# VectorE's norm and gate work behind a pair's second maxima and key rotation, and the routing exponential ahead of the first exponentials

## Chip, cores and metric

The kernel runs on the 8 cores of one Trainium2 chip. Each core computes two of the sixteen sequences and nothing is exchanged between cores. The metric is the device time of the slowest core, in microseconds (us).

## What is computed

A transformer layer in three parts, with D = 128, 512 tokens a sequence, 16 heads of 64, and 8 experts of which 2 are taken:

```python
x = x + 0.5 * moe(layernorm(x), Wr, Wi, Wo)      # routed experts
x = x + attention(layernorm(x), W_qkv, W_o)      # rotary on 32 of 64 dims, causal
x = x + 0.5 * moe(layernorm(x), Wr, Wi, Wo)
# moe: probs = softmax(xf @ Wr); top 2 of 8; sum over the two of
#      p_k * (xf @ Wi[e_k]) @ Wo[e_k]
# attention: softmax(causal(Q K^T) / sqrt(64)) V, then @ W_o
```

## The kernel before

Every engine runs an order that is written out by hand; semaphores are the only link between them. The product of the two expert matrices is formed once (M). Products that need full precision are done in three passes over a high and a low part (`split_product`, and in `scores` the passes hi-hi, hi-lo, lo-hi). The low part of queries and keys, `qk_lo`, is computed by GpSimd (`low_qk`, L1261), which also multiplies and adds up the rotated queries and keys (`sum_rotated`, L1248 and L1252), adds up the experts (`add_up`, L1274 to L1284) and takes the root of the variance (`norm_rstd`, L1239).

Attention goes in pairs of heads, eight pairs for each of the two batches (b = 0, 1) of a core. A pair has three units of query tiles, `UNITS = [[3], [2, 0], [1]]`, each for two heads. For a unit TensorE computes scores, VectorE adds the mask and takes the row maxima (`maxima`, L1083), ScalarE takes the exponentials (`exps`, L743), TensorE turns them (`turn_probs`, L515), ScalarE copies them to SBUF (`copy_pt`, L755), and at last TensorE weighs the values (`weigh_values`, L532). Units lie in five banks of PSUM that are used in turn: `scores` waits at L489 for the copy of the unit five back. For the third scores of a pair that is the first unit's first head of the same pair; for the first scores of the next pair the second unit's first head.

TensorE's order in a pair (L624 on) is: scores 0, turn of the pair before, query projection two pairs ahead, scores 1, key projection, weighing of values of the pair before, turn 0, `spread_den` (L543, turns the inverse denominators), scores 2, turn 1 (first head, then second), extras. Extras (table EXTRAS) are pieces of other parts of the layer: values of the next batch (V), expert products (Y1 of the next batch, Y2 of the batch before), output projection (O), the transposes of normed tokens (T, T1, T2; `turn`, L401) and router logits (L1, L2).

ScalarE's order (L815 on) is: copy of the last unit of the pair before, high part of the next queries and keys, exponentials 0, routing exponential (`route_exps`, L692, table ROUTE_EXP), exponentials 1, copy of unit 0, copy of the spread denominators, exponentials 2, copy of unit 1.

VectorE's order (L1189 on) is: maxima 0, place a, query rotation (`rotate`, L1042 and L1043), extras, place b, maxima 1, key rotation, places c and d, maxima 2, `normalise` (L1108), extras, place e, `invert` (L1093, L1096), place f, late extras. What stands at a place is in the table VECTOR: S is `norm_stats` (L895 to L905), A is `norm_apply` (xn, L912), G is `rank_experts`, P is `gates` (L962 to L983). GpSimd walks the same table for the roots that belong to S.

Place b holds four jobs: A2 of the batch before at pair 1 (batch 1 only), P1 of the next batch at pair 2 (batch 0 only), S of the next batch at pair 5 (batch 0 only) and P2 of the batch before at pair 5 (batch 1 only). The routing exponential runs at pair 2 of batch 0 and at pair 5 of batch 1.

```python
VECTOR = {
    (1, 'b'): [('A2', -1)],
    (2, 'b'): [('P1', 1)],
    (5, 'b'): [('P2', -1), ('S', 1)],
...
ROUTE_EXP = {
    (2, 'mid'): [('L1', 1)],
    (5, 'mid'): [('L2', -1)],
```

Of the kernel before, what the change touches and what calls it, by code (L numbers as in the profile page):

```python
# [104 lines left out]
def jobs(table, p, slot, first, last):  # L105
    return [u for u in table.get((p, slot), ()) if not (first and u[1] < 0) and not (last and u[1] > 0)]
# [78 lines left out]
def build(nc, x, w_qkv, w_o, w_r, w_i, w_out, cos_q, sin_q, cos_k, sin_k, ident_d, rank_d, mask_d, out):  # L185
    outer = ExitStack()
    with outer:
# [23 lines left out]
        with ExitStack() as st:  # L211
# [132 lines left out]
            def unit_no(pair, u, a):  # L344
                return pair * 6 + 2 * u + a
# [11 lines left out]
            def pair_no(b, shift, p):  # L357
                return (b + shift) * NPAIR + p
# [8 lines left out]
            with nc.Block() as block:  # L367
# [302 lines left out]
                def _(act):  # L670
# [64 lines left out]
                    def exps(b, p, u):  # L735

                        pair = pair_no(b, 0, p)
                        for a in range(2):

                            act.wait_ge(max_done, unit_no(pair, u, a) + 1)  # L740
                            for i in UNITS[u]:
                                cols = slice(PROB_AT[i], PROB_AT[i] + (i + 1) * P)
                                ex = act.activation(probs[:, a, cols], probs[:, a, cols], ACT.Exp, scale=-1.0,  # L743
                                                    bias=negmax[:, a, i:i + 1], accum_out=den[:, p % 2, i, a:a + 1])
                            ex.then_inc(exp_done, 1)
# [13 lines left out]
                    def high_qk(b, sh, p):  # L759

                        k, r = pair_no(b, sh, p), pair_no(b, sh, p) % 3

                        act.wait_ge(qk_sum, 2 * k + 2)
                        if k > 1:

                            act.wait_ge(scores_ready, unit_no(k - 2, 2, 1) + 1)
                        act.activation(qk_hi[:, k % 2, :, :], rot[:, r, 0:3:2, :], ACT.Copy).then_inc(parts_high, 1)  # L767
# [9 lines left out]
                    def route_exps(b, p, place, first, last):  # L777
                        for unit, sh in jobs(ROUTE_EXP, p, place, first, last):
                            route_exp(unit[1:], b, sh)
# [35 lines left out]
                    def body(b, first, last):  # L815
                        for p in range(NPAIR):
                            sh, pp = before(p)
                            nsh, pn = after(p, 1)
                            started = not (first and p == 0)

                            nsh, pn = after(p, 1)
                            more = not (last and nsh)
                            if started:
                                copy_pt(b, sh, pp, 2)
                                if more:
                                    high_qk(b, nsh, pn)
                            exps(b, p, 0)
                            route_exps(b, p, "mid", first, last)
                            run(extras(p, "mid", first, last), b, first)
                            exps(b, p, 1)  # L830
                            if not started:
                                high_qk(b, nsh, pn)
                            copy_pt(b, 0, p, 0)
                            if started:
                                copy_r(b, sh, pp, first and p == 1)
                            run(extras(p, "post", first, last), b, first)
                            exps(b, p, 2)
                            copy_pt(b, 0, p, 1, (0,))
                            run(extras(p, "end", first, last), b, first)
                            copy_pt(b, 0, p, 1, (1,))  # L840
                            run(extras(p, "late", first, last), b, first)
# [16 lines left out]
                def _(dve):  # L858
# [178 lines left out]
                    def rotate(b, sh, p, n):  # L1037

                        r = pair_no(b, sh, p) % 3
                        o = bank_of("K" if n else "Q", b, sh, p)  # L1040
                        swap = [(i + ROPE // 2) % ROPE for i in range(ROPE)]
                        dve.tensor_tensor(rot[:, r, n, :], o, tables[:, n, :], ALU.mult)  # L1042
                        dve.stream_shuffle(rot[:, r, n + 1, :], o, mask=swap).then_inc(shared_read_dve, 1)  # L1043
# [107 lines left out]
                    def own(b, p, place, first, last):  # L1151

                        for unit, sh in jobs(VECTOR, p, place, first, last):
                            {"S": norm_stats, "A": norm_apply, "G": rank_experts, "P": gates}[unit[0]](unit[1:], b, sh)
# [34 lines left out]
                    def body(b, first, last):  # L1189
                        for p in range(NPAIR):  # L1190
                            sh, pp = before(p)
                            nsh, pn = after(p, 2)
                            started, more = not (first and p == 0), not (last and nsh)

                            maxima(b, p, 0)
                            own(b, p, "a", first, last)
                            if not started:
                                rotate(0, 0, 1, 0)
                            elif more:
                                rotate(b, nsh, pn, 0)  # L1200
                            run(extras(p, "mid", first, last), b)
                            own(b, p, "b", first, last)
                            maxima(b, p, 1)
                            if started and more:
                                rotate(b, nsh, pn, 2)
                            own(b, p, "c", first, last)
                            own(b, p, "d", first, last)
                            maxima(b, p, 2)
                            run(extras(p, "post", first, last), b)
                            if started:  # L1210
                                normalise(b, sh, pp, first)
                            run(extras(p, "end", first, last), b)
                            own(b, p, "e", first, last)
                            invert(b, 0, p)
                            if not started:
                                rotate(b, nsh, pn, 0)
                                rotate(b, nsh, pn, 2)
                            own(b, p, "f", first, last)
                            run(extras(p, "late", first, last), b)
# [13 lines left out]
                def _(pool):  # L1233
# [76 lines left out]
                    def roots(b, p, places, first, last):  # L1310

                        for place in places:
                            for unit, sh in jobs(VECTOR, p, place, first, last):
                                if unit[0] == "S":
                                    norm_rstd(unit[1:], b, sh)
# [35 lines left out]
                    def body(b, first, last):  # L1351
                        for p in range(NPAIR):
                            started = not (first and p == 0)
                            nsh, pn = after(p, 2)
                            more = not (last and nsh)
                            sh1, p1 = after(p, 1)
                            roots(b, p, "a", first, last)
                            if started and not (last and sh1):
                                low_qk(b, sh1, p1)
                            if not started:  # L1360
                                sum_rotated(0, 0, 1, 0)
                                low_qk(0, 0, 1)
                            elif more:
                                sum_rotated(b, nsh, pn, 0)
                            run(extras(p, "mid", first, last), b)
                            roots(b, p, "b", first, last)
                            if started and more:
                                sum_rotated(b, nsh, pn, 2)
                            roots(b, p, "cd", first, last)
                            for slot in ("post", "end"):  # L1370
                                run(extras(p, slot, first, last), b)
                            if not started:
                                sum_rotated(b, nsh, pn, 0)
                                sum_rotated(b, nsh, pn, 2)
                            run(extras(p, "late", first, last), b, last and p == NPAIR - 1)
                            roots(b, p, "ef", first, last)
# [95 lines left out]
```

## Time and profile before

| | us |
|---|---|
| three runs | 286.30, 286.86, 286.93; median 286.86 |
| the profiled execution | 285.9 |
| its span on the slowest core (core 1) | 284.1 |
| spans of all cores | 282.1 to 284.1 |
| mean granted TensorE clock, all cores | 0.920 to 0.934 |
| TensorE busy | 243.2 (86%) |
| VectorE busy | 194.2 (68%) |
| ScalarE busy | 172.3 (61%) |
| GpSimd busy | 160.6 (57%) |

The clock is given as a share of full speed: 1.00 is the upper level of 2.4 GHz, 0.50 the lower of 1.2 GHz. Times are counted from the first instruction. A timeline row gives start and duration, the engine (PE is TensorE, DVE VectorE, ACT ScalarE, POOL GpSimd, PEld the weight load), the line of the kernel, the operation with output and inputs, and in brackets how long the engine had been idle before it and what ended that. An instruction that is held up while it runs shows as a long one, not as idle time in front of it.

### The profile page before, as it was taken

What the parts mean: (1) busy time and instruction counts of PE and PEld (TensorE: products, weight loads), DVE (VectorE), ACT (ScalarE), POOL (GpSimd) and SP (SyncE); (2) the same over time, 40 slices, a digit from 0 to 9 for tenths busy, and PEclk for the clock granted to TensorE, in tenths of its full rate; (3) what the DMA queues carried; (4) which work ended last, traced back from release to release, by engine and by line L of the source; (5) the groups of instructions that cost most, each with busy time, mean ns of one, the idle gap of its engine ahead of it and who ended that gap; (6) DMA issues with size and microseconds to landing.
All of it is one profiled execution on the core that took longest, in us unless ns stands there. A gap on an engine that the chain in (4) does not pass through costs nothing.

```text
span 284.1 us, 4715 instructions; the slowest of 8 cores (282.1 to 284.1 us)
## 1 busy us (share of the span) xinstructions
PE 243.2 (86%) x1525; PEld 174.8 (62%) x1525; DVE 194.2 (68%) x625; ACT 172.3 (61%) x503; POOL 160.6 (57%) x139
## 2 busy tenths in 40 slices
PE   8995385889949999969999996598999949999990
PEld 6884133757546777646767673465778636776870
DVE  1895754575977686987684659676695975652596
ACT  1383035459655858475878871878877467692623
POOL 3074763279553979992855818346847543304375
PEclk9999857699977999986999999599999989999996
DMA  6980000000000000000000000000000000000001
GB/s 155 249 286 2 0 0 1 0 2 0 1 1 2 0 0 2 2 2 0 0 2 0 0 5 0 0 2 0 2 1 2 0 1 2 0 1 2 0 18 57
DMA packets 4328, 5.71 MB, mean 20 GB/s; under 512 B 592, under 2 KB 2896, under 8 KB 4176
## 3 DMA queue, kind: packets, MB, share of 16 engines
q1 hardware_dynamic: 3744, 5.22, 6.6%
q8 instruction: 12, 0.20, 0.3%
q10 hardware_dynamic: 560, 0.20, 0.3%
q14 instruction: 12, 0.10, 0.1%
HBM read 4.89 MB, written 0.52 MB: 19 GB/s over the span
## 4 chain that ended last, share of the span: by engine, by line
PE 64%; DVE 14%; ACT 11%; issue 5%; POOL 5%; DVEq 0%; POOLq 0%; ACTq 0%
PE banks L501 13%; PE banks L515 12%; PE banks L532 9%; ACT probs L743 6%; PE banks L563 5%; PE banks L388 4%; PE banks L381 4%; PE banks L382 3%; PE banks L383 3%; DVE probs L1083 3%; PE banks L469 2%; ACT probsT L755 2%; POOL W_lo L1325 2%; DVE xn L912 2%; PE banks L470 2%
## 5 line engine op out<-in xcount | busy, mean ns | idle before, releaser
L743 ACT ACTIVATE probs<-probs,negmax 128x512 f32<-128x512 f32 (+3 forms) x128 | 70.4, 553 | 37.6 <-DVE negmax L1083 37.6
L1083 DVE CUSTOM_DVE_ANT_0 probs<-banks,causal 128x512 f32<-128x512 f32 (+3 forms) x128 | 56.3, 487 | 44.7 <-PE banks L501 44.4
L755 ACT ACTIVATE probsT<-banks 128x512 f32<-128x512 f32 (+3 forms) x128 | 47.3, 430 | 30.4 <-PE banks L515 30.2
L1261 POOL TENSOR_TENSOR qk_lo<-rot,qk_hi 128x1024 fp32r<-128x1024 f32 x15 | 35.7, 2383 | 46.7 <-ACT qk_hi L767 46.5
L515 PE MATMUL banks<-ident,probs 128*128 128x128 f32 x320 | 50.6, 298 | 0.0
L1248 POOL TENSOR_TENSOR rot<-rot,tables 128x512 f32<-128x512 f32 x30 | 38.4, 1281 | 18.4 <-DVE rot L1043 17.5
L515 PEld LDWEIGHTS banks<-ident,probs 128*128 128x128 f32 x320 | 38.2, 151 | 12.8 <-issue 10.1
L1252 POOL TENSOR_TENSOR rot<-rot 128x512 f32<-128x512 f32 x30 | 38.7, 1291 | 2.4
L501 PE MATMUL banks<-qk_hi 64*128 64x512 f32 (+3 forms) x120 | 24.1, 396 | 17.2 <-ACT probsT L755 17.1
L532 PE MATMUL banks<-probsT,V 128*64 128x512 f32 (+3 forms) x256 | 38.0, 439 | 0.1
L532 PEld LDWEIGHTS banks<-probsT,V 128*64 128x64 f32 x256 | 17.0, 136 | 22.4 <-issue 19.6
L501 PEld LDWEIGHTS banks<-qk_hi 64*128 64x128 f32 x120 | 11.6, 189 | 29.7 <-ACT probsT L755 23.0
L743 ACT ACTIVATION_READ_ACCUMULATOR probs<-probs,negmax 128x1 f32 x128 | 24.2, 189 | 0.0
L1042 DVE TENSOR_TENSOR rot<-banks,tables 128x512 f32<-128x512 f32 x30 | 20.6, 688 | 2.8 <-PE banks L473 2.8
L1043 DVE STREAM_SHUFFLE rot<-banks 128x512 f32<-128x512 f32 x30 | 22.2, 740 | 0.0
L388 PE MATMUL banks<-zeros 128*128 128x512 f32 x69 | 20.0, 440 | 1.3 <-POOL zeros L1330 1.3
L1274 POOL TENSOR_TENSOR Z<-Z 128x512 f32<-128x512 f32 x8 | 10.5, 1318 | 18.8 <-DVE Z L999 17.2
L501 PE MATMUL banks<-qk_hi,qk_lo 64*128 64x512 f32 (+3 forms) x120 | 20.2, 330 | 0.0
L501 PE MATMUL banks<-qk_lo,qk_hi 64*128 64x512 f32 (+3 forms) x120 | 20.1, 329 | 0.0
L469 PE MATMUL banks<-xT_hi,W_hi 128*128 128x512 f32 x32 | 15.9, 498 | 1.7 <-issue 1.5
L388 PEld LDWEIGHTS banks<-zeros 128*128 128x128 f32 x69 | 14.3, 215 | 4.5 <-POOL zeros L1330 1.3
L1239 POOL TENSOR_TENSOR rstd<-var_eps,minus_half 128x4 f32<-128x4 f32 x6 | 6.1, 1022 | 19.2 <-DVE var_eps L905 19.1
(108 smaller groups left out, 450.9 us busy)
## 6 DMA issues: line engine op xcount, KB each, us to landing
wn<-in_L_attn_W_qkv_dram SPq DMA_DIRECT2D x1, 1024.0 KB, 8.6
probsT<-in_L_ffn_Wi_dram SPq DMA_DIRECT2D x2, 256.0 KB, 4.3
probsT<-in_L_ffn_Wo_dram SPq DMA_DIRECT2D x2, 256.0 KB, 5.6
wn<-in_L_attn_W_qkv_dram SPq DMA_DIRECT2D x1, 512.0 KB, 10.7
WoT<-in_L_attn_W_o_dram SPq DMA_DIRECT2D x1, 512.0 KB, 10.7
tables<-in_cos_q_dram SPq DMA_DIRECT2D x1, 256.0 KB, 8.4
tables<-in_sin_q_dram SPq DMA_DIRECT2D x1, 256.0 KB, 8.8
tables<-in_cos_k_dram SPq DMA_DIRECT2D x1, 256.0 KB, 9.1
```

Of the source, the lines that this page charges most:

```text
L388: pe.matmul(o, zeros[:, 0:P], zeros[:, :], start=True, stop=True)
L469: pe.matmul(o, W_hi[:, w, cols], xT_hi[""][:, :], start=True, stop=False)
L501: mm = pe.matmul(unit_bank(pair, u, a)[:, at:at + n], left, right, start=(i == UNITS[u][0] and n_ == 0), stop=ends, skip_group_check=True)
L515: mm = pe.transpose(unit_bank(pair, u, a)[:, to:to + P], probs[:, a, at:at + P], ident[:, :])
L532: mm = pe.matmul(banks[a * DK:(a + 1) * DK, O_BANK, j * P:S], V[:, j, hd * DK:(hd + 1) * DK], probsT[:, a, j, j * P:S], start=(j == 0), st ...
L743: ex = act.activation(probs[:, a, cols], probs[:, a, cols], ACT.Exp, scale=-1.0, bias=negmax[:, a, i:i + 1], accum_out=den[:, p % 2, i, a: ...
L755: cp = act.activation(probsT[:, a, 0:i + 1, i * P:(i + 1) * P], of.rearrange("p (j c) -> p j c", c=P), ACT.Copy)
L1043: dve.stream_shuffle(rot[:, r, n + 1, :], o, mask=swap).then_inc(shared_read_dve, 1)
L1083: mx = dve.tensor_tensor_reduce(probs[:, a, cols], unit_bank(pair, u, a)[:, at:at + (i + 1) * P], causal[:, S - (i + 1) * P:S], -1.0, 3e38 ...
L1248: pool.tensor_tensor(rot[:, r, n + 1, :], rot[:, r, n + 1, :], tables[:, n + 1, :], ALU.mult).then_inc(sin_done, 1)
L1252: pool.tensor_tensor(rot[:, r, n, :], rot[:, r, n, :], rot[:, r, n + 1, :], ALU.add).then_inc(qk_sum, 1)
L1261: pool.tensor_tensor(qk_lo[:, k % 2, :, :], rot[:, r, 0:3:2, :], qk_hi[:, k % 2, :, :].bitcast(F32), ALU.subtract).then_inc(parts_low, 1)
```

## The change

On VectorE the jobs of place b move behind maxima 1 and the key rotation; they stand there in front of place c and maxima 2. On GpSimd the root that belongs to S moves in the same way behind the product and sum of the key rotation. On ScalarE the routing exponential goes from behind the first exponentials to in front of them. Nothing else is touched: same instructions, same tables.

```diff
@@ scalar body
+                            route_exps(b, p, "mid", first, last)
                             exps(b, p, 0)
-                            route_exps(b, p, "mid", first, last)
                             run(extras(p, "mid", first, last), b, first)
                             exps(b, p, 1)
@@ vector body
                             run(extras(p, "mid", first, last), b)
-                            own(b, p, "b", first, last)
                             maxima(b, p, 1)
                             if started and more:
                                 rotate(b, nsh, pn, 2)
+                            own(b, p, "b", first, last)
                             own(b, p, "c", first, last)
                             own(b, p, "d", first, last)
                             maxima(b, p, 2)
@@ gpsimd body
                             run(extras(p, "mid", first, last), b)
-                            roots(b, p, "b", first, last)
                             if started and more:
                                 sum_rotated(b, nsh, pn, 2)
-                            roots(b, p, "cd", first, last)
+                            roots(b, p, "bcd", first, last)
```

## Rows read from the trace of the kernel before

**Rows 1.** The page: busy time of each engine.
```profile
PE 243.2 (86%) x1525; PEld 174.8 (62%) x1525; DVE 194.2 (68%) x625; ACT 172.3 (61%) x503; POOL 160.6 (57%) x139
```

**Rows 2.** Windows: stretch, length, busy PE, PEld, DVE, ACT, POOL, clock, DMA share, GB/s.
```profile
133.00:175.10 42.10, 42.08 (x304) 29.83 (x303) 28.75 (x93) 31.30 (x89) 26.35 (x18) 1.00 0.00 1
185.00:227.00 42.00, 40.62 (x307) 28.79 (x306) 31.75 (x98) 30.98 (x91) 26.29 (x18) 1.00 0.00 1
```

**Rows 3.** Timeline of VectorE, 76 to 85 us.
```profile
77.08 1.23 DVE L971 TENSOR_TENSOR taken<-rank,rank_table 128x32 f32<-128x32 f32 x1
...
78.63 1.07 DVE L983 TENSOR_TENSOR gate<-chosen,inv_total 128x32 f32<-128x32 f32 x1
79.63 0.54 DVE L1083 CUSTOM_DVE_ANT_0 probs<-banks,causal 128x384 f32<-128x384 f32 x1
...
84.08 0.42 DVE L1083 CUSTOM_DVE_ANT_0 probs<-banks,causal 128x256 f32<-128x256 f32 x1 [1.74 <-PE banks L501]
```

**Rows 4.** Timeline of GpSimd, 76 to 84 us.
```profile
78.33 1.32 POOL L1252 TENSOR_TENSOR rot<-rot 128x512 f32<-128x512 f32 x1
82.48 1.27 POOL L1248 TENSOR_TENSOR rot<-rot,tables 128x512 f32<-128x512 f32 x1 [2.83 <-DVE rot L1043]
```

**Rows 5.** Timelines of TensorE and then ScalarE, 78 to 89 us.
```profile
78.82 0.60 PE L543 MATMUL banks<-ident,inv_wide 128*128 128x128 f32 x4
83.03 0.58 PE L501 MATMUL banks<-qk_hi 64*128 64x256 f32 x2 [3.62 <-ACT probsT L755]
88.43 0.52 PE L501 MATMUL banks<-qk_hi 64*128 64x512 f32 x2
...
85.55 1.17 ACT L755 ACTIVATE probsT<-banks 128x384 f32<-128x384 f32 x4
```

**Rows 6.** Timelines of TensorE, third scores: core 1's second, then core 2's two.
```profile
125.03 0.39 PE L501 MATMUL banks<-qk_hi 64*128 64x256 f32 x2 [1.93 <-ACT probsT L755]
...
82.49 0.39 PE L501 MATMUL banks<-qk_hi 64*128 64x256 f32 x2 [3.88 <-ACT probsT L755]
123.60 0.39 PE L501 MATMUL banks<-qk_hi 64*128 64x256 f32 x2 [1.91 <-ACT probsT L755]
```

**Rows 7.** Timelines of GpSimd, VectorE and TensorE, 124 to 130 us.
```profile
124.35 1.02 POOL L1239 TENSOR_TENSOR rstd<-var_eps,minus_half 128x4 f32<-128x4 f32 x1
...
126.81 1.27 POOL L1252 TENSOR_TENSOR rot<-rot 128x512 f32<-128x512 f32 x1
...
126.97 1.95 DVE L912 TENSOR_SCALAR xn<-X,meanvar,rstd 128x128 f32<-128x128 f32 x4
...
128.30 1.15 PE L401 MATMUL banks<-ident,xn 128*128 128x128 f32 x4 [1.16 <-DVE xn L912]
```

**Rows 8.** Timelines of VectorE, GpSimd and TensorE, 172 to 186 us.
```profile
172.14 5.31 DVE L912 TENSOR_SCALAR xn<-X,meanvar,rstd 128x128 f32<-128x128 f32 x4
...
180.22 1.27 POOL L1248 TENSOR_TENSOR rot<-rot,tables 128x512 f32<-128x512 f32 x1 [3.11 <-DVE rot L1043]
...
180.78 0.58 PE L501 MATMUL banks<-qk_hi 64*128 64x256 f32 x2 [5.64 <-ACT probsT L755]
...
185.15 0.60 PE L401 MATMUL banks<-ident,xn 128*128 128x128 f32 x4
```

**Rows 9.** Timelines of TensorE and VectorE, 231 to 236 us.
```profile
231.69 0.45 PE L501 MATMUL banks<-qk_hi 64*128 64x256 f32 x2 [3.89 <-ACT probsT L755]
...
235.52 0.50 PE L501 MATMUL banks<-qk_hi 64*128 64x512 f32 x2
...
232.60 0.42 DVE L1083 CUSTOM_DVE_ANT_0 probs<-banks,causal 128x256 f32<-128x256 f32 x1 [1.60 <-PE banks L501]
```

**Rows 10.** Windows around three waits of TensorE, columns as in rows 2.
```profile
126.30:128.20 1.90, 0.84 (x4) 0.44 (x3) 1.90 (x5) 1.90 (x8) 1.70 (x2) 0.50 0.00 0
180.80:183.90 3.10, 3.10 (x13) 2.49 (x14) 1.84 (x7) 2.50 (x8) 1.96 (x2) 0.50 0.00 0
193.60:197.00 3.40, 2.03 (x18) 1.67 (x20) 2.15 (x7) 3.18 (x11) 2.74 (x3) 1.00 0.00 0
```

## Prediction

> **What bounds the kernel now.** I read the page first, then the two long windows, then the timelines around every entry of VECTOR at place b. TensorE is the busiest engine, 86% of the span, with VectorE next at 68% [rows 1]. Between 133.0 and 175.1 us it is busy for 42.08 of 42.10 us, between 185.0 and 227.0 for 40.62 of 42.00, at full clock [rows 2]. In such stretches nothing but TensorE's own work sets the time, and a microsecond won ahead of them is kept. The time that can be won lies where TensorE stands still, and those places are few and alike: it waits in front of the third scores, `scores(b, p, 2)`, for a copy by ScalarE that stands behind the second exponentials, which wait for VectorE's second maxima, which stand behind norm or gate work. Place b is taken four times: gates of the next batch (batch 0, pair 2, about 76 us), statistics (batch 0, pair 5, 119 us), norm (batch 1, pair 1, 172 us), gates (batch 1, pair 5, 224 us). I take them in turn. The rest of the edit is small: the routing exponential in front of the first exponentials delays those by its own 0.2 us, while the second ones wait on VectorE in both cases, and it is ready long before the gates now ask for it. I cost it at nothing; uncovered it would be 0.2 us twice.
>
> **Site 1, gates at 76 us.** The gates' small operations run from 76.1 to 79.7; two of them last 1.23 and 1.07 us though they write 32 elements a partition, and only then do the second maxima start, at 79.63 [rows 3]. Each of the two ends where an instruction of GpSimd ends: its rotation product ends when the sum starts, at 78.3, and the sum ends at 79.65 [rows 4]. A third one, 0.91 us, ends with the low parts at 77.0. So an operation here costs up to one GpSimd instruction, some 1.3 us. TensorE has finished `spread_den` at 79.4, waits 3.62 us and starts the third scores at 83.03; the next pair's first scores start at 88.43 [rows 5].
> After the change the second maxima follow the query rotation at 75.8 and take 1.4 us, as now (79.63 to 81.0), the key rotation 1.3 us to 78.4, and the gates come after it. The second exponentials run from about 76.5 to 78.5, the copy ends at 79.0, and the third scores start at 79.4, right behind `spread_den`: the 3.6 us of waiting are gone. What is late next is the third maxima, now behind the gates. GpSimd has its key product and sum earlier too, since the key rotation moved up by 2.8 us or more: its instructions then lie without a gap until 82.4 (79.65 plus two of 1.3 and their gaps). The gates start at 78.4 and can be held by each of them, but not past the last one: they end at 82.4. Third maxima at 82.4 instead of 84.08 [rows 3]; from there to the end of unit 1's first copy took 2.1 us (84.08 to 86.15, half of the four copies from 85.55 on [rows 5]), and the next pair's scores wait for exactly that copy (`pt_copied` of the unit five back). They start at 84.5, TensorE having been free at 83.7. Against 88.43 that is 3.9 us. Part of it is clock: TensorE ran this stretch at half clock after its wait. Not every core pays that in full. From the third scores of site 1 to those of site 2 core 1 takes 42.00 us, core 2 41.11 [rows 6]: 0.9 us less, at equal work. So the gain is 3.0 on a core with the shorter slow stretch and 3.9 on the profiled one. As the slowest core counts, I take **3.6**. If the gates slip through with one GpSimd instruction less it is up to 0.8 more, because TensorE is busy until 83.7.
>
> **Site 2, statistics at 119 us.** The third scores move from 125.03 to about 123.1. But the transposes of xn come before the next first scores, and they wait for `rstd`. GpSimd computes it now at 124.35 and then starts the key product and sum, 126.81 plus 1.27 being the end [rows 7]. The change puts `norm_rstd` behind these two (`roots(b, p, "bcd")`): 2.7 us later, ending at 128.1, since GpSimd is without a pause there. What covers this today is that VectorE's first xn, started at 126.97, is held until GpSimd's sum ends anyway: the four take 1.95 us and the transposes start at 128.30 [rows 7]. Afterwards they start within 0.2 us of that. So 1.9 us are won before the transposes and lost in front of them: **0**. Without that hold this move would cost up to 1.3 us. The wait in front of the transposes is 3.2 us in one piece instead of 1.9 and 1.2, and the clock had fallen already [rows 10], so I leave 0.7 us to either side.
>
> **Site 3, norm at 172 us.** The four xn take 5.31 us, because three are held by a GpSimd instruction each (the low parts to 174.5, product, sum to 177.1); TensorE waits 5.64 us and starts the third scores at 180.78 [rows 8]. Afterwards: maxima 172.1 to 173.5, key rotation to 174.8, third scores at 175.4. The xn start at 174.8, and GpSimd now has its key product and sum there as well, from 177.2 to 179.8 instead of 180.22 to 182.8 [rows 8]. Four xn meet four ends (175.8, 177.1, 178.5, 179.8): third maxima at 180.0 instead of 181.8 (1.05 us behind the third scores, as from 83.03 to 84.08 [rows 3, 5]). The transposes of xn for batch 0's second norm need the bank that ScalarE frees behind the third exponentials and one copy, 2.6 us after those maxima (2.1 as at site 1, and its own copy of 0.5): 182.6 instead of 185.15 [rows 8], 2.55 us. TensorE is free at 179.7, so it waits 2.9 us, and a clock fall in front of this pair hurts, because TensorE has only some 1.4 us of slack until 227 [rows 2]. The slow stretch after the wait now lasted 3.1 us or more at 0.50, all of it busy [rows 10]; half of that time is lost. A wait of 1.37 us in 193.6 to 197.0 did not bring the clock down; the one of 1.93 in front of 125.03 was followed by 0.50 [rows 7, 10]. At 2.9 us I expect the fall in about three of four cases. With it TensorE gains 0.3 to 1.1, without it 2.55. I take **1.1**.
> At this site a rule can be weighed against the row. The Trainium skill, SBUF — State Buffer, section "SBUF: two separate sides", says that VectorE and GpSimd share a port pair under an exclusive lock, taken by whichever starts first and kept for the whole instruction. The rows show its effect for three of the four xn. By the rule all four would be held after the move, as I count them; by the row, with one slipping through, the maxima would come at 178.7 and the gain would be 1.3 us more.
>
> **Site 4, gates at 224 us.** As site 1: third maxima behind gates that end with GpSimd's sum at 230.7 to 230.9, instead of 232.6; next first scores at 233.0 instead of 235.52, **2.55** at full clock [rows 9]. TensorE has one expert product only between, is free at 231.0 and waits 2.0 us instead of 3.89. I put the fall of the clock at even; it would cost 1.1 to 1.6 behind it, so I take **1.8**.
>
> **Sum.** 3.6 + 0 + 1.1 + 1.8 = 6.5 us. In the profiled execution, 285.9 us with its span of 284.1, that leads to 279.4; from the median of the three runs, 286.86, to **280.4 us**. GpSimd could be the brake between sites 1 and 2, where it hardly pauses: by its instructions from the weighing of the first experts on, its chain moves by 3.8 us when TensorE's moves by 3.9, so I subtract nothing.
>
> **Rivals.**
> A, as forecast, gain 5.2 to 7.8, 279.1 to 281.7: 0.55.
> B, the clock stays up at sites 3 and 4, or operations slip between GpSimd's instructions: 3.9 + 0 + 2.55 + 2.55 = 9.0, 277.9 us. For it speaks that waits of 1.9 and 1.4 us left it up for a while [rows 7, 10], against it the slow stretches that followed every longer wait. 0.17.
> C, the shorter slow stretch at site 1 was the rule (3.0), site 2 loses 0.7, sites 3 and 4 give 0.3 and 1.0: 3.6, 283.3 us. 0.17.
> D, the wait merely moves: the third maxima are late by as much as the second were. Each site then gives back all; 286.9. Against it: GpSimd's queue ends 1.7 us earlier than the maxima now start at sites 1, 3 and 4, and nothing holds VectorE past its end. 0.04.
> E, slower: at site 2 GpSimd's root behind the key sum becomes the bound of a whole half batch, 2.7 us late, with a clock fall over the four slow microseconds behind it (2.2 us by [rows 10]), while D holds elsewhere. That is 4.9 us, less what is hidden today (1.3): 290.5 us. It decides from the point where the root ends later than 128.1. Against it: VectorE could not use the root earlier today. 0.05.
> The remaining 0.02 lies above and below these.
>
> **How the numbers follow.** The likeliest is A, 280.4. The range from 277.4 to 283.4 takes in A, B and most of C. About 0.2% (0.6 us) is what can be told from no change here. Faster: A, B, C, so 0.90. Same: most of D, 0.04. Slower: E and what is left, 0.06.
>
> **What would show it.** Right: no wait in front of the third scores at sites 1, 3 and 4; second maxima directly behind the query rotation; the gates' long operations ending at GpSimd's boundaries, up to the sum; transposes at site 2 at an unchanged distance from the root of xn; a wait of 2 to 3 us in front of the transposes of site 3 and in front of the first scores behind site 4. Wrong, if the clock after those waits stays at 1.00 (then 278), if a pair between sites 1 and 2 gets longer because GpSimd is full (then 1 to 3 us less), or if the third maxima start later than GpSimd's key sum ends.

## The result, and the profile after

The changed kernel takes 0.9859 of the time of before, 95% interval 0.9835 to 0.9883: from 286.7 to about 282.7 us, 4.0 us faster. Run once more beside its parts (`e_change`) it had a ratio of 0.9895 (0.9867 to 0.9924), 3.0 us. Forecast were 280.4 us and a gain of 6.5. In two of the change's first four executions (in none of its six later ones), and in every execution of `e_stats_only` (median 301.37 us) and `e_root_ahead` (293.49), two or more cores ran at a lower clock from the middle of the kernel on, for a cause that stays open; the ratios of the change leave such executions out, and of those two experiments only what lies ahead of that point, or cores without it, is read.

The page of the kernel after, its slowest core (core 3): busy times as in [rows 1], and the clock in 40 slices.

```profile
PE 244.4 (87%) x1525; PEld 175.1 (62%) x1525; DVE 191.9 (68%) x625; ACT 173.0 (62%) x503; POOL 161.1 (57%) x139
...
PEclk9998867699997999995999999869999997999996
```

TensorE, ScalarE and GpSimd work as long as before within 1.2 us, VectorE 2.3 us less; waits have become shorter and have moved. At site 1 (batch 0, pair 2) these are VectorE, GpSimd and TensorE after, in that order, and they answer to [rows 3 to 5].

```profile
77.87 1.21 DVE L965 TENSOR_TENSOR rank<-row,col 128x32 f32<-128x32 f32 x1
79.00 0.16 DVE L968 TENSOR_SCALAR twice<-total 128x4 f32<-128x4 f32 x1
79.11 0.19 DVE L971 TENSOR_TENSOR taken<-rank,rank_table 128x32 f32<-128x32 f32 x1
...
79.34 1.15 DVE L978 TENSOR_TENSOR chosen<-expo,taken 128x32 f32<-128x32 f32 x1
80.59 1.26 DVE L983 TENSOR_TENSOR gate<-chosen,inv_total 128x32 f32<-128x32 f32 x1
81.78 0.41 DVE L1083 CUSTOM_DVE_ANT_0 probs<-banks,causal 128x256 f32<-128x256 f32 x1
...
77.74 1.29 POOL L1252 TENSOR_TENSOR rot<-rot 128x512 f32<-128x512 f32 x1
79.11 1.33 POOL L1248 TENSOR_TENSOR rot<-rot,tables 128x512 f32<-128x512 f32 x1
80.52 1.29 POOL L1252 TENSOR_TENSOR rot<-rot 128x512 f32<-128x512 f32 x1
...
78.75 0.39 PE L501 MATMUL banks<-qk_hi 64*128 64x256 f32 x2
84.00 0.49 PE L501 MATMUL banks<-qk_hi 64*128 64x512 f32 x2 [2.20 <-ACT probsT L755]
```

The third scores (78.75) follow `spread_den` without a wait, where there had been 3.62 us. The gates now run behind the key rotation, and three of their seven operations are long. Each ends where an instruction of GpSimd ends (79.03, 80.44, 81.81), and the third maxima start with the end of GpSimd's key sum. So the wait of TensorE has moved in front of the next pair's first scores, and is 2.20 us.

Sites 2, 3 and 4 after, in the same manner, for [rows 7 to 9]:

```profile
124.09 1.02 POOL L1239 TENSOR_TENSOR rstd<-var_eps,minus_half 128x4 f32<-128x4 f32 x1
125.15 1.12 DVE L912 TENSOR_SCALAR xn<-X,meanvar,rstd 128x128 f32<-128x128 f32 x4 [3.02 <-POOL rstd L1239]
125.64 1.15 PE L401 MATMUL banks<-ident,xn 128*128 128x128 f32 x4 [3.91 <-DVE xn L912]
...
172.92 5.22 DVE L912 TENSOR_SCALAR xn<-X,meanvar,rstd 128x128 f32<-128x128 f32 x4
176.80 1.26 POOL L1252 TENSOR_TENSOR rot<-rot 128x512 f32<-128x512 f32 x1
178.06 0.41 DVE L1083 CUSTOM_DVE_ANT_0 probs<-banks,causal 128x256 f32<-128x256 f32 x1
180.69 1.12 PE L401 MATMUL banks<-ident,xn 128*128 128x128 f32 x4 [3.94 <-ACT V L733]
...
227.61 1.27 POOL L1252 TENSOR_TENSOR rot<-rot 128x512 f32<-128x512 f32 x1
228.85 0.41 DVE L1083 CUSTOM_DVE_ANT_0 probs<-banks,causal 128x256 f32<-128x256 f32 x1
231.08 0.70 PE L501 MATMUL banks<-qk_hi 64*128 64x512 f32 x2 [2.88 <-ACT probsT L755]
```

Windows around TensorE's waits at sites 1 to 4 and over the work behind each (columns as in [rows 2]):

```profile
81.80:84.00 2.20, 0.00 (x1) 0.03 (x1) 1.95 (x9) 1.77 (x7) 0.01 (x1) 1.00 0.00 0
84.30:87.80 3.50, 3.50 (x15) 2.08 (x13) 2.38 (x7) 1.92 (x5) 2.28 (x3) 0.52 0.02 5
120.60:125.60 5.00, 1.12 (x10) 0.86 (x8) 1.83 (x7) 2.47 (x9) 4.28 (x4) 0.98 0.00 0
126.00:131.50 5.50, 5.50 (x23) 3.65 (x23) 3.57 (x12) 3.03 (x7) 0.57 (x1) 0.50 0.00 0
176.80:180.60 3.80, 0.00 (x0) 0.00 (x0) 3.26 (x9) 2.08 (x8) 1.26 (x1) 0.92 0.00 0
180.70:186.50 5.80, 5.80 (x23) 3.97 (x25) 3.36 (x9) 4.02 (x10) 0.57 (x1) 0.50 0.01 3
228.30:231.00 2.70, 0.00 (x0) 0.00 (x0) 2.45 (x8) 1.69 (x7) 0.58 (x1) 1.00 0.00 0
231.10:234.40 3.30, 3.25 (x14) 2.16 (x16) 1.91 (x5) 1.46 (x5) 0.00 (x0) 0.52 0.00 0
```

Behind each of the four waits TensorE works at half clock, for at least 3.5, 5.5, 5.8 and 3.3 us on this core. Not every core pays this at site 1: on cores 2, 6 and 7 the wait is as long (2.17 to 2.19 us), the clock stays up and the site takes 25.6 us; on the other five it takes 27.1 to 27.2.

To weigh the sites by themselves I took from VectorE's timeline of every core the start of each pair's first maxima, and added up the pairs that a site touches. This local time leaves out the rest of the kernel, but not what the clock does within the site. Site 1 is pairs 2 and 3 of batch 0, site 2 pairs 5 to 7, site 3 pairs 1 and 2 of batch 1, site 4 pairs 5 and 6. Mean of eight cores, lowest and highest in brackets, in us:

| | site 1 | site 2 | site 3 | site 4 |
|---|---|---|---|---|
| before | 29.29 (28.90 to 29.76) | 38.39 (38.08 to 38.61) | 29.66 (29.22 to 30.74) | 25.95 (25.53 to 26.59) |
| the change | 26.59 (25.62 to 27.20) | 39.21 (38.28 to 39.80) | 28.83 (28.07 to 29.33) | 24.77 (24.20 to 25.70) |
| change, second time | 26.62 | 39.72 | 29.28 | 24.25 |
| `e_stats_kept` | 26.78 | 38.45 | 28.36 | 25.16 |
| `e_ksum_later` | 23.66 | 38.80 | 25.40 | 21.29 |
| `e_late` | 24.47 | 38.95 | 24.96 | 21.05 |
| `e_warm_kept` | 25.68 | 38.56 | 26.78 | 23.31 |
| `e_quiet_all` | 23.67 | 36.47 | 24.57 | 21.29 |
| `e_quiet_stats` | 23.66 | 34.78 | 24.57 | 21.29 |

The change gains 2.7 us at site 1, loses 0.8 at site 2, gains 0.8 at site 3 and 1.2 at site 4: 3.9, against 4.0 measured. The second time it is 2.7, -1.3, 0.4 and 1.7: 3.4, against 3.0 measured.

### The profile page after: what moved, and what is told of

Its sections match the earlier page's. It is cut to its first block, busy times and chain, and to the rows that moved or that the text cites. A ratio compares the mean times of both kernels' runs of the same rounds, so it can differ in the third digit from the quotient of the medians.

```text
span 280.7 us, 4715 instructions; the slowest of 8 cores (277.3 to 280.7 us)
## 1 busy us (share of the span) xinstructions
PE 244.4 (87%) x1525; PEld 175.1 (62%) x1525; DVE 191.9 (68%) x625; ACT 173.0 (62%) x503; POOL 161.1 (57%) x139
## 3 DMA queue, kind: packets, MB, share of 16 engines
q1 hardware_dynamic: 3744, 5.22, 6.2%
## 4 chain that ended last, share of the span: by engine, by line
PE 55%; DVE 18%; ACT 9%; POOL 9%; issue 5%; DMA 2%; SPq 0%; DVEq 0%; POOLq 0%; ACTq 0%
PE banks L501 13%; PE banks L532 10%; PE banks L515 10%; PE banks L563 4%; ACT probs L743 4%; DVE probs L1083 3%; ACT probsT L755 3%; PE banks L381 3%; PE banks L469 3%; PE banks L383 2%; PE banks L382 2%; POOL W_lo L1325 2%; DVE rot L1043 2%; DMA probsT<-in_L_ffn_Wo_dram 2%; PE banks L473 2%
## 5 line engine op out<-in xcount | busy, mean ns | idle before, releaser
L515 PE MATMUL banks<-ident,probs 128*128 128x128 f32 x320 | 49.2, 291 | 0.0
L515 PEld LDWEIGHTS banks<-ident,probs 128*128 128x128 f32 x320 | 36.9, 147 | 13.3 <-issue 9.3
L501 PE MATMUL banks<-qk_hi 64*128 64x512 f32 (+3 forms) x120 | 25.1, 412 | 7.0 <-ACT probsT L755 7.0
L501 PEld LDWEIGHTS banks<-qk_hi 64*128 64x128 f32 x120 | 12.3, 199 | 19.9 <-issue 12.5
L388 PE MATMUL banks<-zeros 128*128 128x512 f32 x69 | 20.7, 452 | 1.3 <-POOL zeros L1330 1.3
L501 PE MATMUL banks<-qk_lo,qk_hi 64*128 64x512 f32 (+3 forms) x120 | 21.0, 344 | 0.0
L501 PE MATMUL banks<-qk_hi,qk_lo 64*128 64x512 f32 (+3 forms) x120 | 21.0, 343 | 0.0
L469 PE MATMUL banks<-xT_hi,W_hi 128*128 128x512 f32 x32 | 16.8, 524 | 1.7 <-issue 1.5
```

The source lines that it names most:

```text
L388: pe.matmul(o, zeros[:, 0:P], zeros[:, :], start=True, stop=True)
L469: pe.matmul(o, W_hi[:, w, cols], xT_hi[""][:, :], start=True, stop=False)
L501: mm = pe.matmul(unit_bank(pair, u, a)[:, at:at + n], left, right, start=(i == UNITS[u][0] and n_ == 0), stop=ends, skip_group_check=True)
L515: mm = pe.transpose(unit_bank(pair, u, a)[:, to:to + P], probs[:, a, at:at + P], ident[:, :])
```

## The experiments

Theory: the moved work is slow because GpSimd's instructions hold it (an operation of VectorE that meets one ends only when that one ends), so it is late again in front of the third maxima; the new waits of TensorE are then paid twice, as waiting and as clock. Rivals: the moved operations are long for a reason of their own; VectorE is simply full; the waits alone set the time. First come the parts of the change, then the causes.

**The routing exponential alone.**

```diff
+                            route_exps(b, p, "mid", first, last)
                             exps(b, p, 0)
-                            route_exps(b, p, "mid", first, last)
```

> The kernel before with only the routing exponential in front of the first exponentials. Theory: nothing, 0 us (within 0.4 us of before), because the second exponentials wait for VectorE anyway. Rival: the exponential lets the gates start earlier at the second gates (they waited 0.22 us for it), so 0.2 to 1.3 us faster if a GpSimd boundary is caught.

Ratio 0.9997 (0.9985 to 1.0009). This part is worth nothing in front of the old order, as costed.

**The gates alone, and the norm alone.**

```diff
-    (2, 'b'): [('P1', 1)],
+    (2, 'c'): [('P1', 1)],
-    (5, 'b'): [('P2', -1), ('S', 1)],
+    (5, 'b'): [('S', 1)],
+    (5, 'c'): [('P2', -1)],
```

> The kernel before with only the two gate jobs (batch 0 pair 2, batch 1 pair 5) moved behind the second maxima and key rotation. By pair lengths 2.7 + 1.2 us less in the mean: 282.9 (282 to 284). If the parts add up, this gain plus that of norm alone (1.0) is that of the kernel with the statistics kept (4.3).

```diff
-    (1, 'b'): [('A2', -1)],
+    (1, 'c'): [('A2', -1)],
```

> The kernel before with only the norm job A2 (batch 1, pair 1) moved behind the second maxima and key rotation. By the two traces the site gains 0.84 us in the mean of the cores, 0.1 to 1.5 on the slow ones: 0.8 us faster than before (0.1 to 1.5). The prediction on record had 1.1 (0.3 to 2.55).

Gates: 0.9910 (0.9880 to 0.9940), 2.6 us, and its median of 284.66 lies above the range that was expected. Its two sites gain the expected 3.9 (26.63 and 24.73 us), site 3 is 0.5 longer and site 2 0.4 shorter. In the profiled execution the eight cores are 3.3 us shorter in the mean, but the slowest, which counts, takes 284.0 us where before had 284.1. Norm: 0.9964 (0.9939 to 0.9988), 1.0 us, as expected. The two add up to 3.6, against the 4.3 of `e_stats_kept` below; the intervals are too wide (0.9 and 0.7 us to either side) to say that anything is missing.

**The statistics alone, and the change without them.**

```diff
-    (5, 'b'): [('P2', -1), ('S', 1)],
+    (5, 'b'): [('P2', -1)],
+    (5, 'c'): [('S', 1)],
```

> The kernel before with only the statistics (job S, batch 0, pair 5) moved behind the second maxima and key rotation, VectorE's part and GpSimd's root both. By the comparison of the two traces this part is a loss: 0.8 us slower than before (0.3 to 1.5). The prediction on record would have 0 (0.7 either way).

> The changed kernel with only the statistics left at their old place on VectorE and GpSimd: gates and norm moved. If the loss at that site is the statistics' own, this is 0.8 us faster than the change (281.8 where the change has 282.6). If the loss comes from the other sites (GpSimd's chain arriving later), it is the same as the change.

Of the first only pairs 5 and 6 of batch 0 are read. Pair 5 takes 15.06 to 15.17 us where before had 14.82 to 14.88, pair 6 12.3 to 13.1 where before had 11.6 to 12.1. That is a loss, in the sense expected, of about 0.3 us by order and up to 1 by clock. The second, which is the change less this job, has a ratio of 0.9849 (0.9835 to 0.9862) and 38.45 us at site 2, the value of before. The change in its two runs had 0.9859 and 0.9895: by the totals the statistics cost 0.3 us (within the intervals) or 1.3 us (beyond them), by site 2 0.8 or 1.3.

Only 0.3 us of this is firm: pair 5 takes 15.14 to 15.19 us on all cores of both runs of the change, and 14.81 to 14.86 on all of `e_stats_kept`. The rest lies in how long the clock stays down behind the transposes. Three cores of the change (1, 4, 7) with a shorter slow stretch take 38.3 to 38.5 us at site 2, as before; and with the statistics at their old place two cores of `e_stats_kept` take 39.4, and `e_ksum_later` and `e_late` 38.8 and 38.95 in the mean.

**GpSimd's root ahead of the key sum again.**

```diff
+                            roots(b, p, "b", first, last)
                             if started and more:
                                 sum_rotated(b, nsh, pn, 2)
-                            roots(b, p, "bcd", first, last)
+                            roots(b, p, "cd", first, last)
```

> The changed kernel with GpSimd's root ahead of the key product and sum again; VectorE's statistics stay behind the second maxima. Theory 1 (the loss at that site is the order on GpSimd, the root 2.7 us later): xn starts 1 to 2 us earlier, 0.8 us or more faster than the change. Theory 2 (the hold of xn by GpSimd's instructions covers the order): the first xn is held to the end of the key sum anyway, and the gain is within 0.3 us.

On cores 2 to 7 pair 5 takes 14.6 us where the change had 15.16 and `e_stats_kept` 14.84, and site 2 38.0 in five of them, 39.2 in one: some 1 us less than the change. Theory 1 fits the size. But the rows of core 2 show that the hold is there too:

```profile
121.01 1.02 POOL L1239 TENSOR_TENSOR rstd<-var_eps,minus_half 128x4 f32<-128x4 f32 x1
122.11 1.26 POOL L1248 TENSOR_TENSOR rot<-rot,tables 128x512 f32<-128x512 f32 x1
...
122.07 3.24 DVE L912 TENSOR_SCALAR xn<-X,meanvar,rstd 128x128 f32<-128x128 f32 x4 [0.34 <-POOL rstd L1239]
...
123.60 0.30 PE L401 MATMUL banks<-ident,xn 128*128 128x128 f32 x1 [2.26 <-DVE xn L912]
124.86 0.99 PE L401 MATMUL banks<-ident,xn 128*128 128x128 f32 x3 [0.95 <-DVE xn L912]
```

The root is 2.7 us earlier in GpSimd's queue, but the four xn take 3.24 us instead of 1.12, because product and sum stand right behind it. The order costs 2.7 us, and its reversal gives 2.1 back to the hold; the difference of 0.6 is what pair 5 gained.

**GpSimd kept quiet while the gates and xn run.** The key product and sum wait for the third maxima at sites 1, 3 and 4; the statistics are kept at their old place.

```diff
+KEY_SUM_LATER = ((0, 2), (1, 1), (1, 5))
...
                             if started and more:
+                                if (b, p) in KEY_SUM_LATER:
+                                    pool.wait_ge(max_done, unit_no(pair_no(b, 0, p), 2, 1) + 1)
                                 sum_rotated(b, nsh, pn, 2)
```

> The changed kernel with the statistics kept (282.4 us) and, at the other three sites, GpSimd's key product and sum held back until the third maxima are through. Theory 1 (the moved work is late because GpSimd's instructions hold it): the gates and xn end 2 to 2.6 us earlier (behind the query sum), TensorE's waits of 2.2, 3.9 and 2.9 us shrink to under 1.5, clock falls vanish: 5 to 8 us faster, 275 to 277. Theory 2 (the moved operations are long for a reason of their own): their times and the total stay, 282.4. Risk: qk_sum comes later for the pair after next, which has 2 us of room.

272.74 us, ratio 0.9491 (0.9450 to 0.9532), 9.6 us faster than with the statistics kept and more than theory 1 forecast. VectorE, GpSimd and TensorE at site 1, then VectorE and TensorE at site 3, and the window behind TensorE's wait there:

```profile
78.45 1.18 DVE L967 TENSOR_TENSOR rank<-row,col 128x32 f32<-128x32 f32 x1
...
79.89 0.19 DVE L980 TENSOR_TENSOR chosen<-expo,taken 128x32 f32<-128x32 f32 x1
80.18 0.19 DVE L985 TENSOR_TENSOR gate<-chosen,inv_total 128x32 f32<-128x32 f32 x1
80.33 0.42 DVE L1085 CUSTOM_DVE_ANT_0 probs<-banks,causal 128x256 f32<-128x256 f32 x1
...
78.30 1.28 POOL L1254 TENSOR_TENSOR rot<-rot 128x512 f32<-128x512 f32 x1
81.24 1.29 POOL L1250 TENSOR_TENSOR rot<-rot,tables 128x512 f32<-128x512 f32 x1 [1.66 <-DVE negmax L1085]
...
82.57 0.50 PE L503 MATMUL banks<-qk_hi 64*128 64x512 f32 x2 [0.20 <-ACT probsT L757]
...
169.61 3.04 DVE L914 TENSOR_SCALAR xn<-X,meanvar,rstd 128x128 f32<-128x128 f32 x4
...
175.20 0.66 PE L403 MATMUL banks<-ident,xn 128*128 128x128 f32 x4 [1.76 <-ACT V L735]
...
176.80:180.00 3.20, 3.20 (x13) 2.45 (x15) 2.65 (x8) 3.00 (x7) 0.70 (x1) 0.50 0.00 0
```

The operation that meets the query sum is held for 1.18 us; the same `chosen` and `gate` that took 1.15 and 1.26 us now take 0.19. Nothing in them has changed but what GpSimd does beside them, so the rival of a length of their own is out. TensorE's wait at site 1 falls from 2.20 to 0.20 us. At site 3 two GpSimd instructions are still beside the four xn, which take 3.04 us; the wait is 1.76 us there, more than the 1.5 expected, and on five of eight cores the clock still falls behind it.

**The work behind the third maxima instead.**

```diff
                             maxima(b, p, 2)
+                            own(b, p, "l", first, last)
```

(A2, P1 and P2 stand at place l, the statistics at b.)

> Statistics kept; gates and norm behind the third maxima instead of behind the key rotation (a place of its own). Theory 1 (what is late after the change is the third maxima behind the moved work): TensorE's waits at the three sites go, clock falls with them, some 8 us faster than with the statistics kept: 274 (271 to 278). Theory 2 (VectorE itself is the bound after the move: normalise, inverses, weighing and the next first maxima come later): 280 to 284.

274.0 us, ratio 0.9531 (0.9494 to 0.9568), the forecast of theory 1. So what counted after the change was that the third maxima stood behind the moved work. VectorE was not full: with the same instructions the three sites are 2.3, 3.4 and 4.1 us shorter than in `e_stats_kept`.

**Matmuls on zeros in TensorE's waits.** The change with the statistics kept, and as the last extras of the three pairs, at site 3 in front of the transposes (of the edit only the lines that matter are shown):

```diff
+KEEP = {(0, 2): 9, (1, 1): 17, (1, 5): 12}
...
+                            if (b, p) in KEEP:
+                                pe.wait_ge(pt_copied, unit_no(pair_no(b, 0, p), 0, 1) + 1)
+                                keep_warm(unit_bank(pair_no(b, 0, p) + 1, 0, 0), KEEP[(b, p)])
```

> The changed kernel with the statistics kept, and matmuls on zeros (9, 17 and 12 of 512 columns) in the waits of TensorE at the three sites; nothing else. Theory 1 (part of the missing gain is the clock that falls in the new waits): clock 1.00 behind all three, pair lengths there like those of the lucky cores, 1.5 + 1.2 + 1.3 us less on the slow cores, 279.0 (278 to 281). Theory 2 (the waits alone set the time): 282.4 or more.

278.58 us, ratio 0.9697 (0.9657 to 0.9736): faster than without the added matmuls by 3.8 us by the medians, 4.4 by the ratios. The data come no earlier: on its slowest core the next pair's first scores start 5.23 us after the third scores at site 1, where the change had 5.25, and `chosen` and `gate` take 1.15 and 1.26 us as there. The windows behind the three waits on its slowest core:

```profile
83.00:86.00 3.00, 3.00 (x14) 2.10 (x12) 2.75 (x8) 1.66 (x7) 0.92 (x1) 1.00 0.00 0
178.00:181.00 3.00, 2.88 (x17) 1.79 (x15) 1.64 (x4) 2.57 (x9) 0.00 (x0) 1.00 0.00 0
228.00:231.00 3.00, 2.75 (x24) 1.70 (x22) 2.02 (x8) 2.16 (x5) 0.41 (x1) 1.00 0.02 5
```

The clock is 1.00 in all three. By the pairs the clock alone cost 1.1, 1.6 and 1.9 us at sites 1, 3 and 4, and the spread between cores is gone: at site 1 seven cores lie within 0.02 us of 25.64, the time of the three cores of the change whose clock had stayed up. So the waits alone do not set the time. What `e_ksum_later` gains beyond this at the same sites, 2.0, 1.4 and 2.0 us, is shorter waiting.

**The change again, and the two versions that follow from all this.** `e_quiet_all` is `e_ksum_later` with the same hold-back at site 2, where the key product waits for xn, and a few matmuls on zeros, `KEEP = {(0, 5): 3, (1, 1): 7, (1, 5): 3}`. (The hold-back at site 2 and the added matmuls come together here; no run separates them.) `e_quiet_stats` is that one with the statistics moved after all:

```diff
+                                if (b, p) == (0, 5):
+                                    pool.wait_ge(xn_done, norms("T", b, 1) * QT)
                                 sum_rotated(b, nsh, pn, 2)
... (e_quiet_stats on top of it)
-    (5, 'b'): [('S', 1)],
-    (5, 'c'): [('P2', -1)],
+    (5, 'c'): [('P2', -1), ('S', 1)],
-                            roots(b, p, "b", first, last)
+                            roots(b, p, "bc" if (b, p) == (0, 5) else "b", first, last)
...
```

> The changed kernel again, to compare with the parts: 282.5 us (281.5 to 283.5), ratio to before 0.985. With the statistics kept it measured 282.4; the pair lengths say that the statistics cost 0.8 us, so this should be 0.3 to 1.2 us above it if they do, and level with it if the slowest core hides the cost.

> The kernel with GpSimd's key product and sum held back at the gates and norm (272.7 us), and in addition: at the statistics' pair they wait for xn, so that xn is not held; a few matmuls on zeros in TensorE's remaining waits (3, 7, 3). Theory (holds and the clock behind waits are what is left): 1.0 us from xn, up to 1.3 at batch 1 pair 1 from the clock, so 270.5 (269 to 272). Rival: the waits are too short to matter and the added matmuls delay: 272.7 or more.

> The same with the statistics behind the second maxima on VectorE, and GpSimd's root ahead of the key product, which waits for xn. Theory: with neither the order on GpSimd nor the hold in its way, this part of the change now gains: 1.5 us faster than the kernel with the statistics kept, 269 (267.5 to 270.5). Rival: the wait merely moves in front of the transposes, no difference. (In the earlier runs with moved statistics the clock stayed low after about 140 us; if it does here, only the pair lengths before that tell.)

The change: 283.88 us, ratio 0.9895 (0.9867 to 0.9924), 1.5 us above `e_stats_kept`, just beyond what was expected. `e_quiet_all`: 269.91, ratio 0.9416 (0.9385 to 0.9447). `e_quiet_stats`: 267.75, ratio 0.9351 (0.9325 to 0.9377), 18.9 us faster than before and the best of all kernels here, by 2.2 us. The gain is where it was expected, at site 2 (36.47 to 34.78). GpSimd, VectorE and TensorE there:

```profile
118.96 1.02 POOL L1247 TENSOR_TENSOR rstd<-var_eps,minus_half 128x4 f32<-128x4 f32 x1
121.26 1.29 POOL L1256 TENSOR_TENSOR rot<-rot,tables 128x512 f32<-128x512 f32 x1 [1.28 <-issue]
...
120.01 1.12 DVE L920 TENSOR_SCALAR xn<-X,meanvar,rstd 128x128 f32<-128x128 f32 x4 [0.32 <-POOL rstd L1247]
...
120.50 1.01 PE L403 MATMUL banks<-ident,xn 128*128 128x128 f32 x4 [0.51 <-DVE xn L920]
```

The wait in front of the transposes is 0.51 us where the change had 3.91. So moving the statistics pays here; what made it a loss in the change was the order on GpSimd, and with the order put right most of the gain was still lost to the hold (`e_root_ahead`).

## Why the prediction was right, and where it was not

**The direction and the mechanism** held. All four third scores start earlier, at sites 1, 2 and 4 with no wait at all and at site 3 with one of 0.37 us; second maxima stand behind the query rotation; the third maxima are the next thing late, and at sites 1, 3 and 4 they start where GpSimd's key sum ends (81.78 against 81.81, 178.06 against 178.06, 228.85 against 228.88). The size is off. Of the 6.5 us forecast 4.0 came, then 3.0: the first time, 282.7, lies inside the range, the second, 283.7 by its ratio, just above its end of 283.4. Both miss the band of rival A, the forecast itself (279.1 to 281.7), and lie next to rival C's 283.3.

**One term was too long at all four sites**: how long TensorE still has work after the third scores have started. From the prediction's own times this is 4.3 us at site 1 (79.4 to 83.7), 2.0 at site 2, 4.3 at site 3 (175.4 to 179.7) and 3.2 at site 4 (227.8 to 231.0). Measured are 3.05, 1.64, 3.03 and 2.34. The likely reason is the clock of the rows: before, these stretches ran wholly or in part at half clock, behind the wait that the change removes. An expert product took 1.43 us there at site 1 (85.59 to 87.02); at full clock it takes 0.78 (80.16 to 80.94). So TensorE stood still longer than forecast, the clock fell, and the work behind the waits became slower.

**Site 1**, forecast 3.6, measured 2.7. Up to the next first scores the forecast was close: they start 5.25 us after the third scores, forecast 5.1. But "TensorE having been free at 83.7" failed, by the term above: it waited 2.20 us, not 0.8, and on five of eight cores the clock fell behind this wait. `e_warm_kept` prices it at 1.1 us in the mean of the cores, which covers the 0.9 that is missing.

**Site 2**, forecast 0 with 0.7 either way, measured -0.8 and -1.3. The order of things was right: root 2.7 us later, transposes starting with it. But they start 0.53 us behind its end, where the prediction had 0.2: before, the first xn had been held to the end of GpSimd's sum and was done with it; now it only starts behind the root. That matches the 0.3 us by which pair 5 is longer. The term that was too small is the clock, of which the prediction said that it "had fallen already". Of the work from the transposes on, at least 4.5 us ran at half clock before, and 6.4 us now:

```profile
128.30:132.80 4.50, 4.50 (x17) 3.11 (x17) 3.17 (x10) 1.69 (x5) 0.00 (x0) 0.50 0.00 0
...
125.70:132.10 6.40, 6.40 (x29) 4.53 (x29) 4.46 (x13) 3.63 (x8) 1.17 (x1) 0.50 0.00 0
```

(The first is core 1 before, the second core 3 after.)

**Site 3**, forecast 1.1, measured 0.8 and 0.4. All four xn were held (5.22 us, third maxima at 178.06, GpSimd's last end 178.06), as counted; the version with one slipping through did not come. By the Trainium skill, SBUF — State Buffer, section "SBUF: two separate sides", the lock is kept for the whole instruction, and the trace agrees with it here. The wait was 3.94 us, not 2.9, by the term above. The fall, given three in four, came on every core, for a shorter stretch on three of them (28.07 us against 29.3).

**Site 4**, forecast 1.8, measured 1.2 and 1.7. TensorE waited 2.88 us instead of 2.0, again by the term above, and the fall, put at even, came on all cores. `e_warm_kept` puts its price at 1.9 us, above the 1.1 to 1.6 in the sum.

**The exponential** was costed at nothing and is nothing (0.9997).

**Rivals.** C came nearest, in its number (283.3) and roughly in its parts: 3.0, -0.7, 0.3 and 1.0 against 2.7, -0.8, 0.8 and 1.2. Its reason at site 1 is half the story: four of eight cores had the shorter slow stretch before (28.9 us against 29.5 to 29.8), but what was missing there came from the new wait and its clock. B (clock stays up) did not happen by itself, but its number was good: with the clock kept up by hand and the statistics kept the kernel takes 278.6 us, and B said 277.9 with no loss at site 2; by the pairs both gain 9.0. D's mechanism, the wait moving to the third maxima, is what happened in part: the prediction saw that it is bounded by GpSimd's queue, and that bound decided the size at three sites. E, the root as a bound, is what site 2 shows on a small scale; it cost 0.8 to 1.3 us with the clock, 0.3 without, not enough to turn the sign.

**What the prediction did not see** is how large the hold was as a target. It used GpSimd's queue as an upper bound for the delay and stopped there. Holding two of its instructions back at each of three sites gives 9.6 us on top of the change with the statistics kept, more than twice what the change gives.

## What to carry to other kernels

When small work is moved past a wait, look at what another engine runs beside it at the new place: an operation of 0.19 us cost 1.2 there. Where one engine holds another, try to delay the one that nobody waits for: here that was worth more than moving the one that is late. Price the work between two waits at the clock it will have, not at that of the row it is read from: here a stretch of 3.05 us was priced at 4.3, which hid a wait long enough to be followed by half clock. And when a step has a partner on another queue (here the root on GpSimd), move the two apart in the sum: the same move of the statistics was a loss with the root behind the key sum, and a gain of 1.7 us with the root ahead of it and the key sum held back until xn was done.

## What had not been expected of the hardware

The hold is not a matter of sizes: `taken` with two inputs in SBUF took 0.19 us at 79.11, at the end of the gap of 0.08 us between two instructions of GpSimd, while `chosen`, of the same form and 0.23 us later, took 1.15.

Waits of TensorE as short as 1.76 us (`e_ksum_later`, site 3), with full clock during the wait, were followed by half clock once the work had started again. And the same wait did not do so everywhere: three of that run's eight cores waited as long and kept the clock at 1.00, as did three of the change's at site 1 with 2.17 to 2.19 us, where on the other five 2.17 to 2.20 was followed by the fall. What decides between them was not tried and stays open.
